# TensorE's order in two cross attentions: pairs of key tiles in place of single ones

## What was changed

TensorE's loop now takes two slots at a time: both turns (eight transposes), then the score chunks of both, then both products of the weighted sum, then the small work of both slots. ScalarE and VectorE keep their order. The buffers of turned tiles become four in place of three, and to make room `scaled` becomes one buffer in place of two, written only once the group before has been normalised.

```diff
@@ -417,7 +417,7 @@
     GROUPS = 2 * B
     AHEAD = 2
     BEHIND = 2
-    P_SLOTS, T_BUFS = 8, 3
+    P_SLOTS, T_BUFS = 8, 4
     SCORE_BANK, SCORE_BANKS = 0, 3
     TURN_BANK, U_BANK, MISC_BANK = 3, 5, 7
     QW = R * TP
@@ -499,7 +499,7 @@
         select = sb("select", [R, R, TP])
         spread = sb("spread", [D, QW])
         minus = sb("minus", [D, D])
-        scaled = [sb(f"scaled{b}", [D, QW]) for b in range(2)]
+        scaled = sb("scaled", [D, QW])
         u_norm = sb("u_norm", [D, H, TP])
         if side:
             side_rows = sb("side_rows", [TP, H // 2, SK])
@@ -640,20 +640,25 @@
                                          start=(h == 0), stop=(h == H - 1))
                     last.then_inc(sg["y_product"], 1)
 
-                for s in range(FIRST, LAST_SLOT):
-                    g, k = divmod(s, NT)
-                    if 0 <= s < GROUPS * NT:
-                        turn(s)
-                    for x in chunks_at(s):
-                        score(*x)
-                    if 0 <= s - BEHIND < GROUPS * NT:
-                        apply(s - BEHIND)
-                    if k == 3 and g >= 4 and g % 4 == 0:
-                        project(g // 4 - 1)
-                    if 0 <= g < GROUPS and k == 5:
-                        turn_inverse(g)
-                    if 0 <= g < GROUPS and k == 7:
-                        spread_inverse(g)
+                for first in range(FIRST, LAST_SLOT, 2):
+                    both = range(first, min(first + 2, LAST_SLOT))
+                    for s in both:
+                        if 0 <= s < GROUPS * NT:
+                            turn(s)
+                    for s in both:
+                        for x in chunks_at(s):
+                            score(*x)
+                    for s in both:
+                        if 0 <= s - BEHIND < GROUPS * NT:
+                            apply(s - BEHIND)
+                    for s in both:
+                        g, k = divmod(s, NT)
+                        if k == 3 and g >= 4 and g % 4 == 0:
+                            project(g // 4 - 1)
+                        if 0 <= g < GROUPS and k == 5:
+                            turn_inverse(g)
+                        if 0 <= g < GROUPS and k == 7:
+                            spread_inverse(g)
 
             @block.scalar
             def _(act):
@@ -694,9 +699,9 @@
 
                 def copy_scaled(g):
                     act.wait_ge(sg["inverse_spread"], g + 1)
-                    if g >= 2:
-                        act.wait_ge(sg["u_made"], g - 1)
-                    act.activation(scaled[g % 2][:], ps[:, MISC_BANK, 0:QW], ACT.Copy).then_inc(sg["scaled_ready"], 1)
+                    if g:
+                        act.wait_ge(sg["u_made"], g)
+                    act.activation(scaled[:], ps[:, MISC_BANK, 0:QW], ACT.Copy).then_inc(sg["scaled_ready"], 1)
 
                 for s in range(FIRST, LAST_SLOT):
                     g, k = divmod(s, NT)
@@ -799,7 +804,7 @@
                     half, own = (g // 2) % 2, (g % 2) * 2 * R
                     dve.tensor_tensor(u_norm[:, own:own + 2 * R, half * S:(half + 1) * S],
                                       ps[:, U_BANK + g % 2, 0:QW].rearrange("p (h q) -> p h q", q=S),
-                                      scaled[g % 2][:].rearrange("p (h q) -> p h q", q=S), ALU.mult).then_inc(
+                                      scaled[:].rearrange("p (h q) -> p h q", q=S), ALU.mult).then_inc(
                         sg["u_made"], 1)
 
                 def add_y(t):
```

## What the kernel has to compute

```python
# second layer: latents x (16 batches, 56 rows, 128), 16 heads of 64
kv = concatenate([layer_norm(ctx), lat], axis=1) @ Wkv       # 1556 keys
attn = softmax((lat @ Wq)_heads . k_heads * 64 ** -0.5)
x = x + (attn . v_heads) @ Wout

# last layer: 16 heads of 64, bias (1, 16, 56, 1500), mask (16, 1, 1, 1500)
scores = einsum('bqhd,bkhd->bhqk', x @ Wq, ctx @ Wk) + bias + mask
x = x + (softmax(scores) . (ctx @ Wv)) @ Wo
```

## Where the time went without the edit

| what | value |
|---|---|
| time, median of 3 | 4133.33 us (4131.78 to 4135.58) |
| profiled execution | 4122.3 us, span 4120.5 us |
| TensorE busy | 3016.2 us (73% of the span) |
| VectorE busy | 2328.6 us (57%) |
| ScalarE busy | 1951.3 us (47%) |
| mean granted TensorE clock | 0.853 of full speed |
| TensorE busy, 2050 to 2250 us (second layer's attention) | 196.44 of 200 us, granted clock 1.00 |
| TensorE busy, 3200 to 3400 us (last layer's attention) | 191.61 of 200 us, granted clock 1.00 |
| VectorE busy in the same two stretches | 162.15 and 164.71 us |
| ScalarE busy in the same two stretches | 144.76 and 143.18 us |

### Its profile

One profiled execution on the slowest core, in us unless ns is written; L12 is line 12 of the kernel. 1 busy time (PEld: TensorE's weight loads), 2 busy tenths in 40 slices (PEclk: granted clock), 3 DMA queues, 4 the chain that ended last, 5 costly groups with the idle time before them and its releaser, 6 DMA issues. The chain is left out here.

```text
span 4120.5 us, 58669 instructions
## 1 busy us (share of the span) xinstructions
PE 3016.2 (73%) x19113; PEld 2390.8 (58%) x19113; DVE 2328.6 (57%) x6888; ACT 1951.3 (47%) x4297; POOL 851.3 (21%) x628
## 2 busy tenths in 40 slices
PE   2888887777884114899999984565999999926355
PEld 1444444556563112899999972353888888825344
DVE  4555555522523432788888764423888888744553
ACT  0333333222323442777777751113777777716455
POOL 0000000200201440000000000003666666534332
PEclk7899999778786556999999995787999999968777
DMA  4333331000012443111111100015121111158864
GB/s 116 96 99 90 81 93 28 3 25 22 2 34 81 143 142 116 61 41 45 45 41 41 41 6 11 23 41 169 60 64 53 59 54 54 33 144 212 219 171 120
DMA packets 192732, 306.82 MB, mean 74 GB/s; under 512 B 15809, under 2 KB 141098, under 8 KB 191962
## 3 DMA queue, kind: packets, MB, share of 16 engines
q1 hardware_dynamic: 167898, 215.17, 18.1%
q0 software_dynamic: 24576, 88.44, 8.4%
HBM read 220.37 MB, written 46.33 MB: 65 GB/s over the span
## 5 line engine op out<-in xcount | busy, mean ns | idle before, releaser
L729 POOL TENSOR_TENSOR sb_p<-sb_side_rows,sb_mask_rows 112x500 f32<-112x500 f32 x384 | 508.2, 1360 | 1545.9 <-DMA sb_side_rows<-side_rows 1314.0
L755 DVE TENSOR_TENSOR sb_pt_lo<-ps,sb_pt_hi 125x448 fp32r<-125x448 f32 x800 | 496.5, 621 | 253.9 <-ACT sb_pt_hi L686 253.1
L692 ACT ACTIVATE sb_p<-sb_p,sb_less_max 112x500 f32<-112x500 f32 (+1 forms) x768 | 548.2, 714 | 106.7 <-DVE sb_less_max L774 106.7
L686 ACT ACTIVATE sb_pt_hi<-ps 125x448 fp32r<-125x448 f32 x800 | 433.8, 542 | 343.4 <-PE ps L598 341.7
L598 PEld LDWEIGHTS ps<-sb_ident,sb_p 112*125 112x125 f32 x3200 | 464.5, 189 | 102.2 <-issue 60.0
L598 PE MATMUL ps<-sb_ident,sb_p 112*125 112x112 f32 x3200 | 477.3, 271 | 29.0 <-DVE sb_pt_lo L755 26.8
L586 PE MATMUL ps<-sb_ct_hi,sb_q_hi 128*112 128x500 f32 (+2 forms) x896 | 383.9, 428 | 71.2 <-DVE sb_ct_lo L742 47.9
L2138 PE MATMUL ps<-sb_weighed,sb_ident 112*112 112x128 f32 x1536 | 219.0, 296 | 261.4 <-ACT sb_weighed L2124 256.3
L2138 PEld LDWEIGHTS ps<-sb_weighed,sb_ident 112*112 112x112 f32 x1536 | 191.5, 190 | 289.0 <-ACT sb_weighed L2124 288.7
L1198 DVE TENSOR_REDUCE sb_part_max<-ps 112x1 f32<-112x500 f32 x384 | 248.6, 675 | 158.0 <-PE ps L1057 158.0
L587 PE MATMUL ps<-sb_ct_hi,sb_q_lo 128*112 128x500 f32 (+2 forms) x896 | 327.1, 365 | 0.0
(11 more groups left out here) (289 smaller groups left out, 5534.8 us busy)
## 6 DMA issues: line engine op xcount, KB each, us to landing
sb_keys<-sb_k_high SPq DMA_DIRECT2D x128, 187.5 KB, 4.2
sb_raw<-ctx SPq DMA_DIRECT2D x32, 750.0 KB
qk<-sb_qk_a SPq DMA_DIRECT2D x8, 1792.0 KB, 6.6
sb_q_lo<-qk SPq DMA_DIRECT2D x32, 448.0 KB, 3.3
sb_raw<-ctx1T SPq DMA_DIRECT2D x16, 778.0 KB, 5.7
sb_w<-f_w SPq DMA_DIRECT2D x48, 256.0 KB, 2.9
sb_ct<-ctxT SPq DMA_DIRECT2D x16, 750.0 KB, 4.3
sb_keys<-sb_k_low SPq DMA_DIRECT2D x64, 187.5 KB, 4.3
```

The source lines that it names most:

```text
L686: act.activation(pt_hi[b][:], ps[0:KT, TURN_BANK + s % 2, 0:QW], ACT.Copy).then_inc(sg["pt_high"], 1)
L692: act.activation(p[u][:, k0:k1], p[u][:, k0:k1], ACT.Exp, bias=less_max[:, u:u + 1], accum_out=part_sum[:, g % 2, r, j:j + 1]).then_inc(sg ...
L729: pool.tensor_tensor(p[slot_of(g, r)][:, k0:k1], side_rows[:, hp, k0:k1], mask_rows[:, k0:k1], ALU.add).then_inc(sg["biased"], 1)
L755: dve.tensor_tensor(pt_lo[b][:], ps[0:KT, TURN_BANK + s % 2, 0:QW], pt_hi[b][:].bitcast(F32), ALU.subtract).then_inc(sg["pt_low"], 1)
```

## A guess before measuring

The prediction took TensorE to bound both attentions. With a steady gain of about 0 and 14 + 7 us of added stalls, 4133 + 21 = 4154 us; it predicted 4153 us, range 4106 to 4192, chance of slower 0.60.

## On the chip

Run time went up by 0.77%.

The kernel with the order in pairs takes 4165.84 us (median of 5 runs, 4157.56 to 4179.20); before it took 4134.78 us in the same comparison. The ratio is 1.0077, 95% interval 1.0055 to 1.0099: slower by 31 us.

A forecast was written before the change was run, and what follows sets the result against it.

The forecast's parts named there:

- 21 us of added time: Forecast loss over both attentions: 14 us in the third and 7 in the second, added to 4133 us.
- The gain in the steady state is about 0.: TensorE's loop without stalls: eight turns in a row pay eight weight loads, so a pair still takes 3.43 us.
- The strongest rival, a switching cost: First score product's extra 0.07 us halves; 400 pairs give back 28 us, time 4105; chance of faster 0.25.
- About 0.8 us are spare in pairs, where 1.6 were.: Turn banks: time between the end of VectorE's subtraction and the turn needing the bank falls from 1.6 to 0.8 us.
- Each burst stops TensorE up to 0.8 us more; 14 us in the last layer, 7 in the second.: Two bursts of extra splits for each of 16 batches: at most 26 us in the third attention, 14 taken, half in the second.
- the mean of 1.1 us over a stretch of 200 us: Length the forecast took for each extra split in a burst, from the profile's rows for 3200 to 3400 us.

## Review

### Why the prediction was right, and where it was not

**The outcome.** The forecast was a slower kernel, 4153 us in a range of 4106 to 4192; measured were 4165.84 us against 4134.78, a ratio of 1.0077. The sum had 21 us of added time, the times say 31, and the two attentions 37. The main cause is the one forecast: with eight turns in a row, the last four need a turn bank whose low part VectorE makes only at the end of its round, and where VectorE has extra work, TensorE stands still between the fourth and the fifth turn. Moving the second set of turns behind the first score chunk, and nothing else, gave 4127.41 us, no slower than before (ratio 0.9999, 0.9986 to 1.0013). Spreading the extra work over every second slot gave 4127.87 us.

**"The gain in the steady state is about 0."** Nothing was won, as forecast. The first score product behind turns is recorded 0.07 us longer than its like, and the forecast read that as a weight load which a short transpose can't cover, and which each of eight transposes pays as each of two times four did. The trace after bears the size out: a transpose follows the one before after 0.11 us in a run of eight as of four, and four more turns take 0.43 us. The strongest rival, a switching cost that would be halved and give back 28 us, is out. That the weight load is what sets the 0.11 us stays a reading, which no run tried. A small loss had been taken for nothing: pairs without a stall take 3.450 us in the last layer, where two slots of before take 3.435, and 3.154 against 3.145 in the second, some 5 us in all.

**"About 0.8 us are spare in pairs, where 1.6 were."** Near. In the trace after, half of the second turns start 0.72 us or more after VectorE's low part ended in the last layer and 0.63 us in the second; 0.15 us is the least that is ever seen, so 0.5 to 0.6 us are spare. By the same measure 1.2 to 1.45 us were spare before.

**"Each burst stops TensorE up to 0.8 us more; 14 us in the last layer, 7 in the second."** This is the step that was mis-sized. The attention of the last layer grew by 26.1 us, that of the second by 10.9. There was one large stall for a batch and not two middling ones: the step from the fourth to the fifth turn was longer by 2.36 us in the last layer and by 1.22 us in the second, each in 14 groups; the second burst, the splits of the values, cost 0.18 us in the last layer and 0.5 us in the second. Three things had been left out:

- VectorE's operations with both inputs in SBUF are longer while GpSimd works. In the last layer the subtraction of 500 columns had a median of 1.30 us before, where GpSimd's additions run, and with these cut to 8 columns it took 0.67. The pair order also changed how VectorE met GpSimd: the subtraction of 896 columns took 1.63 us before and 2.02 after. With the additions cut, the pair kernel took 4134.16 us, and the long stall was 1.04 us. The forecast had used the mean of 1.1 us over a stretch of 200 us without asking what was in it. How much of the 31 us between the orders this makes is open, as the order of before was not run with the additions cut. The Trainium skill has the mechanism, in "SBUF — State Buffer", section "SBUF: two separate sides": the port pair that VectorE and GpSimd share is "an exclusive lock, not a bandwidth split", taken by a VectorE operation with two SBUF inputs against a GpSimd operation that reads SBUF. The runs agree: a subtraction of 8 columns took 1.10 us in the last layer and 0.17 in the second, which has no GpSimd work.
- The stalls of 2.2 us cost the clock as well. Behind 10 of the 14 the granted clock was at half speed for a few microseconds, score products followed after 0.42 us in place of 0.23, and over both attentions the score and weighted products lost 16.9 us to the half clock, where they lost 1.6 before. The kernel before waited 0.93 and 0.81 us with work between, and its clock stayed full.
- Stalls also went away. Before, TensorE waited 37 us over both attentions ahead of the first turns of slots and 22 us around the spread of the reciprocals; in pairs these were 2 and 1 us. I read this as VectorE catching up during the wait between the turns. So 75 us of new stalls came to 18 on balance. The forecast had neither the 75 nor the 56 nor the 15 of the clock; that its sum came within some 10 us of the measured one is in part luck, because two large terms that it lacked nearly cancel.

**What stays open.** The 0.01 to 0.015 us of each pair are too little to be placed at one step; without any split of a next batch the attentions in pairs were still 10.2 us longer (1460.0 against 1449.8 us), of which about 5 are stalls at the start and the end of each attention. That the half clock comes from the length of the single stall fits the runs here: waits up to 1.6 us left it full, 10 of 14 waits of 2.2 us did not, nor did one of 2.86 us in the pair kernel with the extra work spread. But no run changed the stall's length alone, and it does not say why four waits of 2.2 us left the clock full. The waits of 2.2 us also stand between two sets of transposes, so that 3.6 us or more passed there from one product to the next; which of the two lengths matters is not shown.

### What to carry to other kernels

Grouping like instructions of one engine shortens the time that another has to give a buffer back: count the slack of the last member of the group, not of the first, and set against it the largest burst on the engine that frees the buffer. A recorded start or length of a matmul behind shorter ones is no proof of a cost of changing kind: here a transpose took its 0.11 us in a run of eight as in a run of four. Where such grouping is wanted all the same, spread the burst or keep the member with the least slack apart; here both gave the time of before, and neither a gain.

### What the runs showed of the hardware

- VectorE's subtraction with both inputs in SBUF took 0.85 to 1.10 us for 8 columns while GpSimd added 500 columns at 1.36 us each, and 0.16 to 0.17 us in the layer without GpSimd. For 896 columns it took 2.02 us with the additions and 1.09 without, so the extra time does not shrink with the operation, as a wait for the other engine would not.
- 10 of 14 stalls of TensorE of 2.2 us were followed by the half clock (0.50 over 3167.10 to 3170.40 us in the profile after), while stalls of 0.9, 1.0 and 1.5 us, in other kernels of the same shape, were not.
- Transposes of 112 rows with a weight load each follow one another after 0.11 us, in runs of four as of eight. The score product behind them is recorded 0.04 us after the last one and 0.07 us longer than its like, together the same 0.11.
